# Six transformer layers in four hand-written lists: an item over five steps, and scores of even and odd heads in turn into two banks

## The chip, the cores and the metric

The kernel runs on the 8 cores of one Trainium2 chip. Each core computes one of the 8 sequences of the batch; the cores share nothing. The metric is the device time of the slowest core, in microseconds (us), as the median of several executions.

## What is computed

Each core has a sequence of 512 tokens with 128 features. Four blocks follow one another, each behind a residual and a layer norm: a memory filter (FSMN), six transformer layers with local attention, a recurrence over the 512 tokens, and a mixture of experts. The change touches the second block. Of the reference, cut to what matters there:

```python
for i in range(6):                       # DEPTH
    x = attn_layer(shift_tokens(x), Wqkv[i], q_scale[i], k_scale[i], Wo[i]) + x
    x = ffn_layer(shift_tokens(x), ln_g[i], ln_b[i], W1[i], b1[i], W2[i], b2[i]) + x
# attn_layer: 16 heads of 64; q and k are normalised, scaled and rotated; windows of 32 tokens
sim = einsum('bhwie,bhwje->bhwij', bq, bk2) * 8.0    # a window sees itself and the one before
attn = softmax(where(mask, -max, sim), -1)
out = einsum('bhwij,bhwje->bhwie', attn, bv2)
```

## The kernel before

`stage_layers` cuts the sequence into 4 units of 128 tokens. An item is a unit of a layer: 24 items, numbered layer by layer. Each of the four engines runs a list written out by hand, the bodies of the four `for s in steps()` loops. A call such as `scores(s, 1, lag=2)` works on item `s - lag`, and does nothing where there is no such item. So a pass of the loop (a step) works on several items at once, each at another place of its way. Engines run their lists in order and wait for each other by semaphores: the first call in a list whose input is not there holds everything behind it.

An item's way:

- VectorE's `shift_unit` splits the shifted x into two parts. It needs `ended` of the item four before (the same unit of the layer before).
- TensorE projects q and k in four blocks of 512 columns (`project_qk` 0 to 3, line 541, banks bankA 0 and 1 in turn) and v in two (`project_v`). ScalarE squares each q or k block (`square`, L759), VectorE rotates it (`rotate`, L1030 and L1036) and sums the squares (`squares`, `floors`). GpSimd takes the root (`root`), adds the halves of the rotation (`add`) and scales k (`norm`).
- TensorE transposes the blocks (`turn_qk`, L571, banks bankT in turn), ScalarE copies them out (`copy_qk`, L775).
- `scores(s, q)`, q from 0 to 3, holds four heads: q 0 and 2 the even heads of a half, q 1 and 3 the odd ones. It writes the mask into one bank (L605), adds the products of four heads over 64 partitions (L608), and, in units other than the first, rewrites the slots of the last window (L613, L617). q 0 and 2 use bank 0 of bankS, q 1 and 3 bank 1. VectorE takes the maximum (`maximum`, L1077) and scales it (`offset`, L1088), ScalarE takes four exponentials with sums (`exponentials`, L796), VectorE inverts the sums (`invert`, L1096). `scores` of q waits for the exponentials of q - 2.
- VectorE and GpSimd scale the probabilities (`normalise`, L481, two groups each), TensorE transposes them (`turn_p`), ScalarE copies (`copy_p`, L784), TensorE multiplies with v (`values`, two halves, L638 and L639; even heads in the lower 64 output partitions, odd heads in the upper ones), ScalarE copies (`copy_o`), TensorE projects out (`output`, L652).
- The feed-forward part: `attended`, `mean`, `centre`, `centred_square`, `variance`, `epsilon`, `ln_root`, `diagonal`, `spread`, `scaling`, `affine`, `gates`, `ups`, `gelu` (three), `hidden` (three), `ffn_output`, `ended` (L1163).

At the last unit of a layer `next_weights` splits the next layer's projection weights on ScalarE and VectorE (L815, L990). SP issues the DMAs of weights and, per item, two of v once `copy_v` is done. `class Entry` begins the recurrence for the first two units: `total`, a deviation, two norms (square, variance, root, diagonal, spread, scale) and a candidate with two tanh; its steps stand in the four lists where `entering(s)` gives a unit, in the steps behind item 20's end.

Banks are the limit of this stage: two bankA, two bankT, two bankS, bankO and bankW take all eight.

## Time and profile before

| | us |
|---|---|
| median of 3 runs | 1069.77 |
| lowest, highest | 1069.57, 1070.65 |
| the profiled execution | 1072.86 |
| its span on the slowest core (core 5) | 1071.0 |
| spans of the eight cores | 1065.7 to 1071.0 |

| core 5 | busy us | share of the span |
|---|---|---|
| TensorE (PE) | 919.5 | 86% |
| VectorE (DVE) | 863.6 | 81% |
| ScalarE (ACT) | 670.6 | 63% |
| GpSimd (POOL) | 434.2 | 41% |

The shares are means over stages with different limits: until 41 us the filter, until some 672 us the layers, then the recurrence and the experts. A busy time is the union of the instructions' spans. Matmuls are pipelined, so the time that a group holds TensorE is read from the start of its first record to the start of the next group. One fp32 matmul makes two records, a transpose one.

### The profile page before, as it was taken

To read this page: it belongs to the slowest core of one execution; us is meant where nothing else is said; L and a number is where in the kernel's file an instruction comes from. 1 tells how busy PE (TensorE), PEld (TensorE's weight loads), DVE (VectorE), ACT (ScalarE), POOL (GpSimd) and SP (SyncE) were. 2 spreads that over 40 slices of the span, in tenths; PEclk is the share of its full clock that TensorE was granted. 3 is DMA by queue.
4 is the path that set the end of the run, shared out by engine and by line. 5 is a ranking of instruction groups with operands and counts; after the bars stand their busy time and mean duration, and the time that the engine had idled before them with its cause. 6 is when DMAs were issued, how large, how long until landed. Compare 5 with 4: busy or idle time off the path is not lost. (4 is left out here: it accounts for less than half of the span.)

```text
span 1071.0 us, 37844 instructions; the slowest of 8 cores (1065.7 to 1071.0 us)
## 1 busy us (share of the span) xinstructions
PE 919.5 (86%) x14714; PEld 735.7 (69%) x14714; DVE 863.6 (81%) x3554; ACT 670.6 (63%) x2474; POOL 434.2 (41%) x366
## 2 busy tenths in 40 slices
PE   7388999999999999999999886678878877778686
PEld 3156878878887887888788675566666666666563
DVE  7288888787788878787888722799999999999765
ACT  0136878877888888788888653455455455555433
POOL 0268677766766766677767602100000000000112
PEclk9669999989999999899999979655555555555589
DMA  3202011110201121020102000100000000000000
GB/s 107 70 10 75 21 53 28 60 53 12 76 11 54 23 73 52 12 75 12 53 14 78 11 1 1 29 5 4 3 5 4 4 4 5 4 4 5 3 0 10
DMA packets 16546, 30.10 MB, mean 28 GB/s; under 512 B 4056, under 2 KB 7408, under 8 KB 16368
## 3 DMA queue, kind: packets, MB, share of 16 engines
q1 hardware_dynamic: 16368, 27.68, 9.1%
q8 instruction: 117, 1.92, 0.7%
q14 instruction: 61, 0.50, 0.2%
HBM read 21.12 MB, written 0.26 MB: 20 GB/s over the span
## 5 line engine op out<-in xcount | busy, mean ns | idle before, releaser
L1754 DVE TENSOR_SCALAR sb_rec_scaled_w<-sb_keep_lru_w,sb_rec_state 128x128 f32<-128x128 f32 x1024 | 246.5, 281 | 1.6
L796 ACT ACTIVATE sb_lay_prob<-ps_lay_bankS,sb_lay_nmax,sb_lay_rn 128x128 f32<-128x128 f32 x384 | 171.6, 468 | 2.9 <-DVE sb_lay_nmax L1088 2.4
L541 PE MATMUL ps_lay_bankA<-sb_keep_wqkv,sb_lay_xs 128*128 128x512 f32 x432 | 143.0, 442 | 26.6 <-DVE sb_keep_wqkv L990 14.8
L912 POOL TENSOR_TENSOR sb_lay_rn<-sb_lay_floor,sb_keep_power 128x8 f32<-128x8 f32 x96 | 158.0, 1646 | 6.9 <-DVE sb_lay_floor L1068 4.5
L1800 DVE TENSOR_TENSOR_SCAN sb_rec_state<-sb_rec_factor,sb_rec_state 128x2 f32<-128x2 f32 x1024 | 143.7, 160 | 12.3 <-ACT sb_rec_factor L1660 4.4
L920 POOL TENSOR_TENSOR sb_lay_rot<-sb_lay_rot,sb_lay_rotb 128x512 f32<-128x512 f32 x96 | 123.4, 1286 | 31.7 <-DVE sb_lay_rotb L1036 31.7
L608 PE MATMUL ps_lay_bankS<-sb_lay_kT,sb_lay_qT 64*128 64x128 f32 x768 | 114.8, 291 | 0.0
L608 PEld LDWEIGHTS ps_lay_bankS<-sb_lay_kT,sb_lay_qT 64*128 64x128 f32 x768 | 96.0, 193 | 27.2 <-issue 27.2
L759 ACT ACTIVATE sb_lay_sq<-ps_lay_bankA 128x512 f32<-128x512 f32 x96 | 58.3, 608 | 73.5 <-PE ps_lay_bankA L541 73.5
L481 POOL TENSOR_TENSOR sb_lay_prob<-sb_lay_prob,sb_lay_rsum 128x512 f32<-128x512 f32 x48 | 50.4, 1050 | 132.5 <-DVE sb_lay_rsum L1096 132.5
L541 PEld LDWEIGHTS ps_lay_bankA<-sb_keep_wqkv,sb_lay_xs 128*128 128x128 f32 x432 | 74.5, 200 | 40.3 <-issue 15.1
L1447 PE MATMUL ps_keep_a0even<-sb_rec_factor,sb_rec_scaled_w 128*32 128x1 f32 x2040 | 72.5, 201 | 29.5 <-ACT sb_rec_factor L1660 6.4
L1447 PE MATMUL ps_keep_a0odd<-sb_rec_factor,sb_rec_scaled_w 128*32 128x1 f32 x2048 | 73.0, 202 | 26.1 <-DVE sb_rec_scaled_w L1754 4.8
L1660 ACT ACTIVATE sb_rec_factor<-ps_keep_a0even 128x1 f32<-128x1 f32 x256 | 43.8, 171 | 74.3 <-PE ps_keep_a0even L1447 74.2
L1660 ACT ACTIVATE sb_rec_factor<-ps_keep_a0odd 128x1 f32<-128x1 f32 x256 | 43.8, 171 | 71.3 <-PE ps_keep_a0odd L1447 71.1
L1447 PEld LDWEIGHTS ps_keep_a0even<-sb_rec_factor,sb_rec_scaled_w 128*32 128x32 f32 x2040 | 51.5, 140 | 52.1 <-DVE sb_rec_scaled_w L1754 30.8
L1447 PEld LDWEIGHTS ps_keep_a0odd<-sb_rec_factor,sb_rec_scaled_w 128*32 128x32 f32 x2048 | 52.0, 141 | 48.4 <-DVE sb_rec_scaled_w L1754 33.3
L796 ACT ACTIVATION_READ_ACCUMULATOR sb_lay_prob<-ps_lay_bankS,sb_lay_nmax,sb_lay_rn 128x1 f32 x384 | 82.0, 214 | 0.0
L1077 DVE TENSOR_REDUCE sb_lay_smax<-ps_lay_bankS 128x4 f32<-128x512 f32 x96 | 65.1, 678 | 19.6 <-PE ps_lay_bankS L617 15.7
L1447 PE MATMUL ps_rec_a1odd<-sb_rec_factor,sb_rec_scaled_w 128*32 128x1 f32 x2048 | 72.3, 200 | 4.7 <-ACT sb_rec_factor L1660 4.4
L1447 PE MATMUL ps_rec_a1even<-sb_rec_factor,sb_rec_scaled_w 128*32 128x1 f32 x2040 | 72.1, 201 | 0.9 <-ACT sb_rec_factor L1660 0.5
L1730 POOL TENSOR_TENSOR sb_rec_base<-sb_keep_x,sb_keep_xn 128x256 f32<-128x256 f32 x2 | 1.7, 837 | 175.1 <-DVE sb_rec_state L1800 175.1
(348 smaller groups left out, 2231.7 us busy)
## 6 DMA issues: line engine op xcount, KB each, us to landing
sb_keep_wraw<-att_wqkv SPq DMA_DIRECT2D x36, 256.0 KB, 6.7
sb_lay_vmix<-sb_lay_vtok SPq DMA_DIRECT2D x48, 128.0 KB, 2.3
sb_lay_wo<-att_wo SPq DMA_DIRECT2D x6, 512.0 KB, 4.8
sb_lay_w<-ffn_w SPq DMA_DIRECT2D x6, 384.0 KB, 5.1
sb_keep_wraw<-moe_w SPq DMA_DIRECT2D x6, 256.0 KB, 4.5
sb_lay_w<-ffn_w SPq DMA_DIRECT2D x6, 192.0 KB, 4.9
sb_lay_scale<-att_scale SPq DMA_DIRECT2D x6, 128.0 KB, 5.9
sb_keep_lru_w<-lru_w SPq DMA_DIRECT2D x1, 576.0 KB, 7.5
```

Of the source, the lines that this page charges most:

```text
L481: eng.tensor_tensor(prob[:, heads, :], prob[:, heads, :], rsum[:, heads].unsqueeze(2).broadcast_to([P, HQ, P]), ALU.mult).then_inc(done, 1)
L541: last = pe.matmul(bank[:, :], xs[a][:, i % 2, :], wqkv[c][:, j, :], start=(n == 0), stop=(n == 2))
L608: last = pe.matmul(bank[:, k * P:(k + 1) * P], qT[rows, pair, :], kT[rows, pair, i % 2, :], start=False, stop=k == HQ - 1 and u == 0, skip ...
L759: act.activation(sq[:, j % 2, :], bankA[j % 2][:, :], ACT.Square).then_inc(sq_done, 1)
L796: last = act.activation(prob[:, place, :], bankS[q % 2][:, k * P:(k + 1) * P], ACT.Exp, bias=nmax[:, place:place + 1], scale=rn[:, i % 2, ...
L912: pool.tensor_tensor(rn[:, i % 2, j, :], floor[:, i % 2, j, :], keep["power"][:, 0:1].broadcast_to([P, HB]), ALU.pow).then_inc(rn_done, 1)
L920: pool.tensor_tensor(rot[:, i % 2, j, :], rot[:, i % 2, j, :], rotb[:, j % 2, :], ALU.add).then_inc(added, 1)
L1077: dve.tensor_reduce(smax[:, heads], bankS[q % 2][:, :].rearrange("p (h e) -> p h e", e=P), AX.X, ALU.max, negate=True).then_inc(smax_done, 1)
L1447: last = pe.matmul(out[m:m + COLS, :], weights[:, m:m + COLS], src, start=start, stop=stop, skip_group_check=True)
L1660: act.activation(factor[n][:, 1, t:t + 1], column(n, t), ACT.Sigmoid, scale=-1.0).then_inc(kept_scaled[n], 1)
L1754: dve.tensor_scalar(scaled_w[n][:, t % 2, :], w[:, W_HF[n], :], v[n][:, t:t + 1], None, ALU.mult).then_inc(kept_scaled[n], 1)
L1800: dve.tensor_tensor_scan(state[n][:, BEFORE:TO, t + 1], factor[n][:, :, t], state[n][:, V:TO + 1, t], 0.0, ALU.mult, ALU.add).then_inc(v_d ...
```

## The change

The change does three things.

1. bankS becomes one tensor of two banks. `scores(s, g)`, g 0 or 1, holds eight heads: both masks, then an even head into bank 0 and an odd head into bank 1 in turn. `maximum`, `offset` and `invert` take eight heads at once. A call of `scores` waits for all exponentials of the call before.
2. The four lists are put in another order, and each engine counts its lags by itself: VectorE works on an item at lags 0 to 4, ScalarE at 1 to 5, TensorE at 2 to 6, GpSimd at 5 to 8. `turn` waits for the same copy as before, now worked out from the order in GROUPS (`copies` and `two_before` count it).
3. The steps of `Entry` stand at lags that put TensorE's of them behind the last item, and `act_tanh` waits for the tanh of the unit before.

Of the diff, the old lists, signatures and checks that stay alike are left out:

```diff
     def act_tanh(self, act, u):
         act.wait_ge(self.cand_in, u + 1)
+        need(act, self.tn_done, u)
...
-    LAG_S, LAG_AV, LAG_WO = 1, 2, 3
+    LAST_LAG = 12
...
-        bankS = [f.ps(f"bankS{i}", [P, BANK]) for i in range(2)]
+        bankS = f.ps("bankS", [P, 2, BANK])
...
+        def entering(s, lag):
+            u = s - lag - (ITEMS - UNITS)
             return u if u in (0, 1) else None
...
-        GROUPS = [("t", 1, LAG_S), ("t", 2, LAG_S), ("p", 0, LAG_AV), ("p", 1, LAG_AV),
-                  ("t", 3, LAG_S), ("p", 2, LAG_AV), ("p", 3, LAG_AV), ("t", 0, 0)]
+        GROUPS = [("p", 1, 5), ("t", 3, 4), ("p", 2, 5), ("p", 3, 5),
+                  ("t", 0, 3), ("t", 1, 3), ("t", 2, 3), ("p", 0, 4)]
...
             def turn(i, name, j, src):
                 n = group(name, j, i)
-                need(pe, t_out, n - 1)
+                if two_before(name, j, i):
+                    pe.wait_ge(*two_before(name, j, i))
...
-            def scores(s, q, lag=LAG_S):
+            def scores(s, g, lag):
                 i = item(s, lag)
                 if i is None:
                     return
                 u = i % UNITS
-                for j in (0, 2) if q < 2 else (1, 3):
-                    pe.wait_ge(t_out, group("t", j, i) + 1)
-                need(pe, exp_done, i * NQ + q - 1)
+                for j in (g, 2 + g):
+                    pe.wait_ge(t_out, copies("t", j, i) + 1)
+                need(pe, exp_done, i * NQ + 2 * g)
                 if i == 0:
                     pe.wait_ge(keep["const_in"], 32)
-                bank = bankS[q % 2]
-                rows = slice(q % 2 * DH, (q % 2 + 1) * DH)
-                pe.matmul(bank[:, :], keep["ident16"][:, :], keep["mask"][:, min(u, 1), :], start=True, stop=False, skip_group_check=True)
+                rows = [slice(par * DH, (par + 1) * DH) for par in range(2)]
+                for par in range(2):
+                    pe.matmul(bankS[:, par, :], keep["ident16"][:, :], keep["mask"][:, min(u, 1), :], start=True, stop=False,
+                              skip_group_check=True)
                 for k in range(HQ):
-                    pair = q // 2 * HQ + k
-                    last = pe.matmul(bank[:, k * P:(k + 1) * P], qT[rows, pair, :], kT[rows, pair, i % 2, :], start=False,
-                                     stop=k == HQ - 1 and u == 0, skip_group_check=True)
+                    for par in range(2):
+                        last = pe.matmul(bankS[:, par, k * P:(k + 1) * P], qT[rows[par], g * HQ + k, :],
+                                         kT[rows[par], g * HQ + k, i % 2, :], start=False, stop=k == HQ - 1 and u == 0,
+                                         skip_group_check=True)
                 if u:
                     last_slots = lambda heads: heads.rearrange("p (k n) -> p k n", n=P)[:, :, LAST:P]
-                    pe.matmul(last_slots(bank[0:WIN, :]), keep["ident16"][:, 0:WIN], last_slots(keep["mask"][:, 1, :]), start=True,
-                              stop=False, skip_group_check=True)
+                    for par in range(2):
+                        pe.matmul(last_slots(bankS[0:WIN, par, :]), keep["ident16"][:, 0:WIN], last_slots(keep["mask"][:, 1, :]),
+                                  start=True, stop=False, skip_group_check=True)
                     for k in range(HQ):
-                        pair = q // 2 * HQ + k
-                        last = pe.matmul(bank[0:WIN, k * P + LAST:(k + 1) * P], qT[rows, pair, 0:WIN], kT[rows, pair, (i - 1) % 2, LAST:P],
-                                         start=False, stop=k == HQ - 1, skip_group_check=True)
+                        for par in range(2):
+                            last = pe.matmul(bankS[0:WIN, par, k * P + LAST:(k + 1) * P], qT[rows[par], g * HQ + k, 0:WIN],
+                                             kT[rows[par], g * HQ + k, (i - 1) % 2, LAST:P], start=False, stop=k == HQ - 1,
+                                             skip_group_check=True)
                 last.then_inc(s_ps, 1)
...
-                act.wait_ge(max_done, i * NQ + q + 1)
+                act.wait_ge(max_done, i * 2 + q // 2 + 1)
...
-                    last = act.activation(prob[:, place, :], bankS[q % 2][:, k * P:(k + 1) * P], ACT.Exp, bias=nmax[:, place:place + 1],
+                    last = act.activation(prob[:, place, :], bankS[:, q % 2, k * P:(k + 1) * P], ACT.Exp, bias=nmax[:, place:place + 1],
...
+            def maximum(s, g, lag):
+                dve.wait_ge(s_ps, i * 2 + g + 1)
+                dve.tensor_reduce(smax[:, g * 2 * HQ:(g + 1) * 2 * HQ], bankS[:, :, :].rearrange("p b (h e) -> p (b h) e", e=P), AX.X, ALU.max,
                                   negate=True).then_inc(smax_done, 1)
...
+            def offset(s, g, lag):
+                both = lambda t: t[:, g * 2 * HQ:(g + 1) * 2 * HQ].rearrange("p (b k) -> p b k", b=2)
+                dve.wait_ge(smax_done, i * 2 + g + 1)
+                dve.wait_ge(rn_done, i * NQK + g + 1)
+                dve.tensor_tensor(both(nmax), both(smax), rn[:, i % 2, g, :].rearrange("p (k b) -> p b k", b=2), ALU.mult).then_inc(max_done, 1)
...
+            def invert(s, g, lag):
+                heads = slice(g * 2 * HQ, (g + 1) * 2 * HQ)
+                dve.wait_ge(exp_done, i * NQ + 2 * g + 2)
                 dve.reciprocal(rsum[:, heads], psum[:, heads]).then_inc(rsum_done, 1)
...
             for s in steps():
+                u = entering(s, 12)
                 if u is not None:
                     pe.wait_ge(v_out, NV * ITEMS)
                     entry.pe_deviation(pe, u)
...
+                project_qk(s, 2, 3)
+                mean(s, 6)
+                scores(s, 0, 4)
+                u = entering(s, 12)
                 if u is not None:
                     entry.pe_variance(pe, 2 * u)
...
+                u = entering(s, 12)
                 if u is not None:
                     entry.pe_spread(pe, 2 * u)
...
+                turn_p(s, 1, 5)
+                turn_qk(s, 3, 4)
+                variance(s, 6)
+                values(s, 0, 5)
+                spread(s, 6)
+                project_qk(s, 3, 3)
+                turn_p(s, 2, 5)
+                gates(s, 6)
+                u = entering(s, 12)
                 if u is not None:
                     entry.pe_variance(pe, 2 * u + 1)
...
+                u = entering(s, 12)
                 if u is not None:
                     entry.pe_spread(pe, 2 * u + 1)
...
+                ups(s, 6)
+                project_v(s, 0, 3)
+                turn_p(s, 3, 5)
+                scores(s, 1, 4)
+                project_v(s, 1, 3)
+                ffn_output(s, 6)
+                turn_qk(s, 0, 3)
+                values(s, 1, 5)
+                turn_qk(s, 1, 3)
+                project_qk(s, 0, 2)
+                project_qk(s, 1, 2)
+                output(s, 5)
+                u = entering(s, 12)
                 if u is not None:
                     entry.pe_candidate(pe, u)
...
+                turn_qk(s, 2, 3)
+                turn_p(s, 0, 4)
...
             for s in steps():
+                u = entering(s, 10)
                 if u is not None:
                     entry.act_square(act, u)
+                centred_square(s, 5)
+                square(s, 2, 2)
+                copy_p(s, 1, 4)
+                copy_qk(s, 3, 3)
+                exponentials(s, 0, 3)
+                copy_o(s, 0, 4)
+                affine(s, 5)
+                square(s, 3, 2)
+                u = entering(s, 11)
+                if u is not None:
+                    entry.act_tanh_tanh(act, u)
+                u = entering(s, 10)
+                if u is not None:
                     entry.act_copy(act, u)
...
+                exponentials(s, 1, 3)
+                u = entering(s, 10)
                 if u is not None:
                     entry.act_square_x(act, u)
...
+                gelu(s, 0, 5)
+                gelu(s, 1, 5)
+                next_weights(s, (2, 3), 2)
+                gelu(s, 2, 5)
+                copy_p(s, 2, 4)
+                copy_p(s, 3, 4)
+                exponentials(s, 2, 3)
+                u = entering(s, 10)
+                if u is not None:
+                    entry.act_tanh(act, u)
+                copy_o(s, 1, 4)
+                square(s, 0, 1)
+                copy_qk(s, 0, 2)
+                copy_qk(s, 1, 2)
+                exponentials(s, 3, 3)
+                copy_qk(s, 2, 2)
+                square(s, 1, 1)
+                copy_p(s, 0, 3)
+                next_weights(s, (4, 5), 2)
+                next_weights(s, (0, 1), 1)
...
             for s in steps():
+                norm(s, 2, 6)
+                root(s, 3, 6)
+                add(s, 0, 5)
+                norm(s, 3, 6)
+                add(s, 1, 5)
+                ln_root(s, 8)
+                normalise(s, 2, 7)
+                u = entering(s, 11)
                 if u is not None:
                     entry.pool_root(pool, 2 * u)
...
+                root(s, 0, 5)
+                u = entering(s, 11)
                 if u is not None:
                     entry.pool_root(pool, 2 * u + 1)
...
+                normalise(s, 3, 7)
+                add(s, 2, 5)
+                if item(s, 5) is not None and (s - 5) % UNITS == UNITS - 1 and s - 5 + 1 < ITEMS:
+                    table_of((s - 5) // UNITS + 1)
+                add(s, 3, 5)
+                root(s, 1, 5)
+                root(s, 2, 5)
...
             for s in steps():
+                u = entering(s, 12)
+                if u is not None:
+                    entry.dve_floor(dve, 2 * u)
+                rotate(s, 0, 1)
+                normalise(s, 1, 3)
+                attended(s, 4)
+                u = entering(s, 12)
+                if u is not None:
+                    entry.dve_diag(dve, 2 * u)
+                squares(s, 0, 1)
+                centre(s, 4)
+                rotate(s, 1, 1)
+                invert(s, 1, 3)
+                maximum(s, 0, 2)
+                epsilon(s, 4)
+                offset(s, 0, 2)
+                next_weights(s, (0, 1), 1)
+                next_weights(s, (4, 5), 2)
+                diagonal(s, 4)
+                u = entering(s, 7)
                 if u is not None:
                     dve.wait_ge(x_ffn, ITEMS - UNITS + u + 1)
                     entry.dve_total(dve, u)
...
+                u = entering(s, 12)
                 if u is not None:
                     entry.dve_scale(dve, u)
...
+                floors(s, 0, 1)
+                squares(s, 1, 1)
+                u = entering(s, 12)
                 if u is not None:
                     entry.dve_floor(dve, 2 * u + 1)
...
+                scaling(s, 4)
+                floors(s, 1, 1)
+                rotate(s, 2, 1)
+                squares(s, 2, 1)
+                rotate(s, 3, 1)
+                copy_v(s, 0, 1)
+                squares(s, 3, 1)
+                floors(s, 2, 1)
+                invert(s, 0, 2)
+                hidden(s, 0, 4)
+                u = entering(s, 12)
                 if u is not None:
                     entry.dve_diag(dve, 2 * u + 1)
...
+                hidden(s, 1, 4)
+                hidden(s, 2, 4)
+                maximum(s, 1, 2)
+                floors(s, 3, 1)
+                ended(s, 4)
+                u = entering(s, 12)
                 if u is not None:
                     entry.dve_normed(dve, u)
...
+                offset(s, 1, 2)
+                if s - 0:
+                    shift_unit(s, 0)
+                copy_v(s, 1, 1)
+                next_weights(s, (2, 3), 1)
+                normalise(s, 0, 2)
```

## Rows read from the trace of the kernel before

**Rows 1.** Busy time by stretch: us, each engine's busy us (instructions), PEclk, DMA share, GB/s.

```profile
294.10:317.20 23.10, 23.10 (x227) 19.31 (x227) 18.92 (x54) 19.66 (x56) 16.24 (x14) 1.00 0.06 13
342.90:364.40 21.50, 21.50 (x201) 18.06 (x200) 17.75 (x52) 18.12 (x53) 15.71 (x14) 1.00 0.06 14
317.20:342.90 25.70, 23.79 (x227) 19.24 (x226) 23.01 (x56) 20.78 (x58) 18.54 (x15) 1.00 0.19 55
219.40:249.70 30.30, 28.39 (x227) 22.97 (x226) 23.56 (x56) 20.95 (x58) 19.06 (x15) 0.83 0.16 47
410.30:440.60 30.30, 28.39 (x227) 23.13 (x227) 23.57 (x55) 20.96 (x58) 19.15 (x15) 0.83 0.15 47
```

**Rows 2.** TensorE's waits, 200 to 600 us: line, releaser, us in total, times, longest.

```profile
PE ps_lay_bankW L660 <- DVE sb_lay_xs L1113: 3.4, 4, 0.8
PE ps_lay_bankA L541 <- DVE sb_lay_rotb L1036: 3.3, 4, 0.8
```

**Rows 3.** Timeline of TensorE: start, us, line, tiles; one call of scores.

```profile
303.93 0.38 PE L605 MATMUL ps_lay_bankS<-sb_keep_mask,sb_keep_ident 128*128 128x512 bf16 x1
304.24 1.16 PE L608 MATMUL ps_lay_bankS<-sb_lay_kT,sb_lay_qT 64*128 64x128 f32 x8
305.33 0.23 PE L613 MATMUL ps_lay_bankS<-sb_keep_mask,sb_keep_ident 128*32 128x128 bf16 x1
305.49 0.44 PE L617 MATMUL ps_lay_bankS<-sb_lay_kT,sb_lay_qT 64*32 64x32 f32 x8
305.85 0.97 PE L541 MATMUL ps_lay_bankA<-sb_keep_wqkv,sb_lay_xs 128*128 128x512 f32 x3
```

**Rows 4.** Timeline of TensorE, a call of scores of a first unit.

```profile
361.99 0.38 PE L605 MATMUL ps_lay_bankS<-sb_keep_mask,sb_keep_ident 128*128 128x512 bf16 x1
...
363.39 0.94 PE L704 MATMUL ps_lay_bankW<-sb_lay_h,sb_lay_w 128*128 128x128 f32 x6
```

**Rows 5.** Timeline of TensorE: half the values; output and a projection of another step.

```profile
309.40 0.39 PE L638 MATMUL ps_lay_bankO<-sb_lay_pT,sb_lay_vtok 128*64 128x96 f32 x4
309.61 0.27 PE L639 MATMUL ps_lay_bankO<-sb_lay_pT,sb_lay_vmix 128*64 128x32 f32 x4
...
310.67 0.66 PE L571 MATMUL ps_keep_a0even<-sb_keep_ident,sb_lay_prob 128*128 128x128 f32 x4
...
321.76 2.05 PE L652 MATMUL ps_lay_bankW<-sb_lay_oT,sb_lay_wo 128*128 128x128 f32 x16
323.57 0.94 PE L541 MATMUL ps_lay_bankA<-sb_keep_wqkv,sb_lay_xs 128*128 128x512 f32 x3
324.35 0.60 PE L571 MATMUL ps_keep_a0odd<-sb_keep_ident,sb_lay_rot 128*128 128x128 f32 x4
```

**Rows 6.** Timeline of ScalarE: a copy, then the four exponentials of a group.

```profile
279.02 0.61 ACT L775 ACTIVATE sb_lay_kT<-ps_keep_a0even 128x512 f32<-128x512 f32 x1
279.50 0.47 ACT L796 ACTIVATE sb_lay_prob<-ps_lay_bankS,sb_lay_nmax,sb_lay_rn 128x128 f32<-128x128 f32 x1
...
280.80 0.49 ACT L796 ACTIVATE sb_lay_prob<-ps_lay_bankS,sb_lay_nmax,sb_lay_rn 128x128 f32<-128x128 f32 x1
```

**Rows 7.** Groups by line, 271.2 to 317.2 us: count, busy us, mean ns, idle before.

```profile
L1036 DVE TENSOR_TENSOR sb_lay_rotb<-ps_lay_bankA,sb_lay_tab 128x256 f32<-128x256 f32 x16 | 6.0, 413 | 0.0
...
L1030 DVE TENSOR_TENSOR sb_lay_rot<-ps_lay_bankA,sb_lay_tab 128x512 f32<-128x512 f32 x8 | 5.5, 682 | 0.0
L1077 DVE TENSOR_REDUCE sb_lay_smax<-ps_lay_bankS 128x4 f32<-128x512 f32 x8 | 5.4, 679 | 1.4 <-PE ps_lay_bankS L617 1.4
...
L1096 DVE RECIPROCAL sb_lay_rsum<-sb_lay_psum 128x4 f32<-128x4 f32 x8 | 1.4, 169 | 0.1
L1088 DVE TENSOR_TENSOR sb_lay_nmax<-sb_lay_smax,sb_lay_rn 128x4 f32<-128x4 f32 x8 | 1.3, 166 | 0.0
```

**Rows 8.** Timeline of VectorE: ended of items 20, 22, 23, the norm of item 23.

```profile
601.24 0.35 DVE L1163 SCALAR_TENSOR_TENSOR sb_keep_x<-ps_lay_bankW,sb_lay_vec,sb_lay_xa 128x128 f32<-128x128 f32 x1 [0.20 <-PE ps_lay_bankW L704]
...
658.56 0.35 DVE L1163 SCALAR_TENSOR_TENSOR sb_keep_x<-ps_lay_bankW,sb_lay_vec,sb_lay_xa 128x128 f32<-128x128 f32 x1 [0.59 <-PE ps_lay_bankW L704]
...
664.10 0.29 DVE L1122 TENSOR_TENSOR sb_lay_yc<-sb_lay_xs,ps_lay_bankW 128x128 f32<-128x128 f32 x1 [0.58 <-PE ps_lay_bankW L660]
...
666.89 0.29 DVE L1144 TENSOR_TENSOR sb_lay_z<-sb_lay_yc,ps_lay_bankW 128x128 f32<-128x128 f32 x1 [0.58 <-PE ps_lay_bankW L674]
...
672.17 0.35 DVE L1163 SCALAR_TENSOR_TENSOR sb_keep_x<-ps_lay_bankW,sb_lay_vec,sb_lay_xa 128x128 f32<-128x128 f32 x1 [0.58 <-PE ps_lay_bankW L704]
```

More of the change, by code:

```diff
@@ L619, in scores, with values @@
                 last.then_inc(s_ps, 1)
-            def values(s, half, lag=LAG_AV):
+            def values(s, half, lag):
                 i = item(s, lag)
@@ L625, in values @@
                 u = i % UNITS
-                pe.wait_ge(t_out, max(group("p", 2 * half + k, i) for k in range(2)) + 1)
+                pe.wait_ge(t_out, max(copies("p", 2 * half + k, i) for k in range(2)) + 1)
                 pe.wait_ge(vmix_in[i % 2], 32 * (i // 2 + 1))
```

250 lines of the change are left out of this document (63 added, 187 removed).

## The prediction

> **What bounds the kernel now.** I read the table of busy times by stretch first. The layers run from about 41 to 672 us of a 1071 us span; the recurrence and the last stage behind them are not touched, so the whole answer lies in these 630 us. In a step of a layer (one item enters, one leaves: 23.1 us) TensorE is busy for all 23.10 us, VectorE for 18.92, ScalarE for 19.66, GpSimd for 16.24 [rows 1]. A busy TensorE can still be a waiting one, so the list of waits comes next: in 400 us TensorE waited 3.4 us for the shifted x and 3.3 for the rotation, in four pieces each, of 0.8 at most [rows 2]. So inside a layer TensorE's list is the bound and the others wait for it. A step with the first unit of a sequence takes 21.5 us; a step at the end of a layer 25.7, since VectorE then splits the next weights and is busy 23.01; two such steps took 30.3 at a granted clock of 0.83, a mean over stretches at 2.4 and 1.2 GHz [rows 1], 4.6 more. Four steps make a layer: 2 x 23.1 + 21.5 + 25.7 = 93.4 us.
>
> **What the scores cost.** One call of scores now holds TensorE from 303.93 to 305.85, 1.92 us: the mask in 0.31, eight half-height records in 1.09, the small mask in 0.16, eight small records in 0.36 [rows 3]. Each change of shape leaves a pause: the mask's 512 columns take at most 0.26 at the rate of the projections (0.78 for three, [rows 5]), I take 0.21, so some 0.1 of its 0.31 passes idle before the half-height records. Four calls: 7.7 us of 23.1. For a first unit a call takes 363.39 - 361.99 = 1.40 [rows 4], four 5.6 us.
>
> **Part 1, two banks in turn.** Per item the change makes two calls of two masks, eight heads, two small masks, eight small heads. Multiplications stay the same; half of the changes of shape go. Even heads lie in partitions 0 to 63 and odd ones in 64 to 127, so neighbours use different halves of the array's rows and write different banks. Whether two such halves run beside each other no row of before shows. The nearest rows are those of the values, where neighbours use different halves of the columns: 16 records of 96 columns and 16 of 32 take 309.40 to 310.67, 1.27 us [rows 5]. One after another, at 1.81/16 = 0.113 us for 128 columns [rows 5], they would take 16 x 0.085 + 16 x 0.045 (the small records' 0.36/8) = 2.08 us; so they do overlap, to about 0.61. For the scores I bound the factor by 0.5 and 1 and take 0.61, as the nearest row.
> One call then takes: masks 0.43 + pause 0.1 + 16 x 0.113 x 0.61 = 1.10 + pause 0.1 + small masks 0.21 + 16 small records at 0.030 x 0.61 = 0.29 + pause 0.12 = 2.35 us (2.1 at 0.5; 3.3 at 1). Two calls 4.7 against 7.7: 3.0 us less per step (1.1 to 3.5). First unit: 2 x 1.85 against 5.6: 1.9 less (0.5 to 2.3).
> The Trainium skill, TensorEngine Tiling (Array Packing), section Key Properties, says that tiles can load weights and multiply in parallel and that a change of tiling mode drains the engine. By it the factor would be near 0.5 and a step 0.25 us shorter than in my sum; the pauses of the rows agree with the drain, the parallel rows are not shown by any row yet.
> VectorE: four maxima of 0.679 become two over 1024 elements. 256 elements take 0.413, 512 take 0.682 [rows 7], so 1024 some 1.22: 2.72 becomes 2.44; two offsets and two reciprocals less, 2 x (0.17 + 0.17) = 0.7 [rows 7], of which I take 0.6. VectorE has 18.0 us of work in a step, ScalarE the same 19.7 as before.
>
> **Part 2, what the shared banks cost.** Before, bank 0 could be filled while bank 1 was emptied. Now a call of scores waits until all exponentials of the call before are done (exp_done), and nothing on TensorE passes it: projections, turns and values of other items are queued behind. The round, twice per item: scores 2.35, maximum 1.22, offset with its small neighbours about 0.25, two exponentials of 1.79 (279.50 to 281.29, [rows 6]); between them ScalarE's list has copy of o, affine, square (3 x 0.48, [rows 6]) in the first round and four copies in the second (1.9); handoffs about 0.4 a round, and in the second the offset stands behind ended, which waits for TensorE's ffn_output: 0.55. Sum: 4.7 + 2.44 + 0.5 + 7.16 + 1.44 + 1.9 + 0.8 + 0.55 = 19.5 us. That is under TensorE's step, by little.
>
> **Part 3, the lists.** TensorE's own work becomes 23.1 - 3.0 = 20.1 us. I then walked its new list for a wait. From the end of the first scores to gates TensorE has two turns (0.9), variance (0.23), half the values (1.27), spread (0.23), a projection (0.78), a turn (0.45): 3.9 us. Gates needs affine, which stands on ScalarE behind the exponentials of those scores: 0.15 + 1.22 + 0.16 + 0.15 + 1.79 + 0.48 + 0.5 + 0.15 = 4.6 us. So TensorE waits 0.7. The other waits of the list come out covered, counted in the same way: the second scores arrive 0.1 after their exponentials; output comes 0.6 after the copy of o; mean comes 1.7 after output, its x after 1.1; GpSimd, 16.2 us of work, delivers the normalised probabilities 0.5 us or more ahead of the turns. A step is 20.1 + 0.7 = 20.8 us, 2.2 less (0 at factor 1, 2.9 without the wait). A first unit: 1.9 less on paper, 1.8 taken. The end of a layer: VectorE's 23.01 becomes 22.1 and its splits stand at three places of two steps; today such a step is 2.6 us longer than the others. I take 1.8 less (0 to 2.9). The weights' DMAs on SP follow the splits as before, and those of v the copies; both have most of a step of cover.
> The lag numbers are offsets of each engine's own count; an item goes through VectorE's list in lags 0 to 4, and from shift to ended it has four steps, as before. So filling costs no further step; I put it at 0 (-5 to +5).
> **Part 4, the tail.** The entry of the recurrence (mean, root and so on for two units) moves from among the last items to behind them. Now: from the end of item 20 to that of 23, 601.24 to 672.17, 71 us with the entry inside; the last item alone takes 672.17 - 658.56 = 13.6 [rows 8]. Without the entry I give item 21 a round of the banks without the qk copies, 17, item 22 about 12.5 (a little less than the last, since its output is ready), item 23 13.6: 43. Then the entry stands bare: per unit a matmul (0.5), twice the chain from centring to scaling (664.10 to 667.18, 3.1, [rows 8]), and a matmul and two tanh with their table, which I put at 2.4: 9.1, for two 18. Sum 61, 10 less (15 less to 3 more). The added wait of tanh for the one before it is on the same engine and costs nothing.
>
> **Sum.** From the end of item 0 to that of item 20 there are 20 steps: 10 x 2.2 + 5 x 1.8 + 5 x 1.8 = 40; tail 10. 1072.9 (the profiled execution) - 50 = 1022.9. It was 3.1 us above the median of the runs, so 1020.
>
> **Rivals.** (a) The halves of rows don't overlap: a step's TensorE work falls by 1.1, the wait of 0.7 stays, 10 x 0.4 and the tail: 14 us, 1056. For it: no row shows overlap of rows. Against: the values' columns do.
> (b) The clock: the drops came at ends of layers, after the step whose TensorE is busy 23.79 of 25.7 us or 28.39 of 30.3 and so idles 1.9 [rows 1]; the new list has a wait in every step. If all five ends drop, 3 x 4.6 = 14 more: 1034.
> (c) Slower: the banks' round becomes the bound. Place: the maximum finds VectorE inside a rotation (0.682 + 2 x 0.413 = 1.5, [rows 7]) and the exponentials stand behind copies that wait for turns. If each of the two handoffs misses by 1.3 in both rounds, 19.5 + 5.2 = 24.7, 1.6 more per step, 20 steps, less the tail: 1092. It decides from 23.6 on. Against: ScalarE and VectorE have 1 to 2.8 us of spare time.
> (d) ScalarE becomes the bound. Its 19.7 us lie 1.1 under 20.8, so it ends the gain there: 20 x 1.1 = 22 less than my forecast, about 1000. The Trainium skill, TensorEngine Tiling (Array Packing), section PSUM Bottleneck, says that tiling speeds TensorE and not the emptying of PSUM; by that rule the step would end at ScalarE's 19.7.
>
> **How the numbers follow.** Forecast 1020: 0.49. (d) 0.06, (a) 0.14, (b) 0.13, (c) 0.15; no change 0.03. A measurement tells 0.2% (2 us) from no change. Faster 0.82, same 0.03, slower 0.15. The range, from ScalarE's bound to (a), 1000 to 1058, leaves out (c) and no change.
>
> **What would show it.** Right: half-height records of both halves that start within some 20 ns of each other, a call of scores near 2.35 us, steps near 20.8, TensorE waiting at gates for affine, VectorE and ScalarE busier by share, entry behind the last ended. Wrong: records 0.11 apart (a); clock 0.8 in most ends of layers (b); TensorE waiting at scores for the exponentials by microseconds in every step (c).

## The result, and the profile after

The changed kernel takes 1042.72 us (1040.94 to 1064.88), the kernel before beside it 1070.0: a ratio of 0.9739 (95% interval 0.972 to 0.9758), 27 us less, where 1020 was forecast. (One execution of the four, the 1064.88, was disturbed by a lower clock on one die and is left out of the ratio.) Profiled execution against profiled execution, as in the forecast's sum, it is 1072.9 to 1040.9: 32 us of the 50.

The table of busy times by stretch, the changed kernel, columns as in [rows 1]: a first unit, two inner steps, and three ends of layers.

```profile
326.70:347.50 20.80, 19.14 (x194) 16.06 (x192) 19.78 (x46) 17.95 (x54) 16.06 (x14) 1.00 0.06 14
257.50:278.90 21.40, 19.85 (x228) 16.81 (x226) 19.54 (x47) 18.81 (x54) 17.46 (x14) 1.00 0.36 95
278.90:301.90 23.00, 20.76 (x234) 17.13 (x234) 22.08 (x48) 19.93 (x58) 17.78 (x14) 1.00 0.06 12
391.80:415.10 23.30, 19.99 (x224) 16.45 (x223) 22.31 (x52) 19.88 (x56) 19.49 (x15) 1.00 0.20 61
301.90:326.70 24.80, 21.48 (x225) 17.47 (x224) 22.33 (x52) 19.88 (x56) 19.50 (x15) 0.93 0.19 58
210.50:236.70 26.20, 22.86 (x224) 18.70 (x223) 22.48 (x51) 20.00 (x56) 19.45 (x15) 0.87 0.18 54
```

TensorE no longer fills its step: 19.85 of 21.4 us, 20.76 of 23.0, where it was busy for all of 23.10 [rows 1]. VectorE, which has less to do, is busy for longer: 22.08 us against the 18.92 of the step with the same work in [rows 1] (a busy time includes the time in which an instruction stands still). The ends of layers differ among themselves by the granted clock: two of the five ran at 2.4 GHz throughout (23.3 us), three have a stretch at 1.2 GHz in them. The timeline of TensorE, one call of scores, answers to [rows 3]:

```profile
265.68 0.59 PE L625 MATMUL ps_lay_bankS<-sb_keep_mask,sb_keep_ident 128*128 128x512 bf16 x2
266.20 1.16 PE L629 MATMUL ps_lay_bankS<-sb_lay_kT,sb_lay_qT 64*128 64x128 f32 x16
267.30 0.29 PE L636 MATMUL ps_lay_bankS<-sb_keep_mask,sb_keep_ident 128*32 128x128 bf16 x2
267.51 0.44 PE L640 MATMUL ps_lay_bankS<-sb_lay_kT,sb_lay_qT 64*32 64x32 f32 x16
267.88 0.55 PE L591 MATMUL ps_keep_a0even<-sb_keep_ident,sb_lay_prob 128*128 128x128 f32 x3
```

267.88 - 265.68 = 2.20 us for the work of two calls of 1.92: sixteen half-height products take the 1.10 that eight took. The trace has them in pairs: the second record of a pair starts 5 to 8 ns behind the first, and the next pair 0.112 us behind this one, the distance at which the eight records of one half followed each other before. So what the change says of the scores, it does. What eats the gain stands in the list of TensorE's waits, 200 to 600 us (columns as in [rows 2]):

```profile
PE ps_lay_bankW L684 <- DVE sb_lay_xs L1144: 17.6, 16, 1.9
PE ps_lay_bankW L698 <- DVE sb_lay_diag L1167: 14.9, 18, 1.3
```

The first answers to the 3.4 us at the mean of [rows 2]; the second is new. Both releasers are small VectorE instructions. Their groups (count, busy us, mean ns, idle before), 200 to 600 us:

```profile
L1108 DVE TENSOR_REDUCE sb_lay_smax<-ps_lay_bankS 128x8 f32<-128x1024 f32 x35 | 42.5, 1215 | 12.0 <-PE ps_lay_bankS L640 11.6
L1144 DVE COPY sb_lay_xs<-sb_lay_xa 64x128 f32<-64x128 f32 x36 | 32.1, 891 | 1.2
L1167 DVE TENSOR_SCALAR sb_lay_diag<-sb_keep_ident,sb_lay_rstd 128x128 f32<-128x128 f32 x19 | 20.1, 1058 | 5.5 <-POOL sb_lay_rstd L971 5.5
```

The maximum is as forecast (1.22). The copies of 64x128 had a mean of 589 ns before, and 224 ns where nothing held them; the diagonal had 286 ns. The timeline of one step of the changed kernel shows what they stand behind:

```profile
262.55 1.67 POOL L952 TENSOR_TENSOR sb_lay_rot<-sb_lay_rot,sb_lay_rotb 128x512 f32<-128x512 f32 x1 [0.29 <-DVE sb_lay_rotb L1069]
262.98 0.28 DVE L1140 TENSOR_TENSOR sb_lay_xa<-sb_keep_x,ps_lay_bankW 128x128 f32<-128x128 f32 x1
263.30 2.00 DVE L1144 COPY sb_lay_xs<-sb_lay_xa 64x128 f32<-64x128 f32 x2
264.17 1.04 POOL L961 TENSOR_TENSOR sb_lay_rot<-sb_lay_rot,sb_lay_rn 128x512 f32<-128x512 f32 x1
265.35 0.38 PE L684 MATMUL ps_lay_bankW<-sb_lay_xs,sb_keep_mean 128*128 128x128 f32 x1 [0.91 <-DVE sb_lay_xs L1144]
```

GpSimd's addition ends at 264.22 and its weighting at 265.21; the two copies fill 263.30 to 265.30, each ending some 80 ns behind one of them. TensorE sat idle for 0.91 us until then (1.85 at the end of a layer). In the same way the diagonal of every item but the last ends 80 ns behind GpSimd's weighing of probabilities (L501), which the new list has right behind the LayerNorm's root:

```profile
269.89 1.04 POOL L501 TENSOR_TENSOR sb_lay_prob<-sb_lay_prob,sb_lay_rsum 128x512 f32<-128x512 f32 x1
269.96 1.05 DVE L1167 TENSOR_SCALAR sb_lay_diag<-sb_keep_ident,sb_lay_rstd 128x128 f32<-128x128 f32 x1 [0.53 <-POOL sb_lay_rstd L971]
```

The Trainium skill, SBUF — State Buffer, section Who interferes with whom, says that VectorE and GpSimd share a pair of SBUF ports as an exclusive lock, that copies and tensor_scalar can take it, and that whoever comes second waits for the other's whole instruction. The ends 80 ns behind agree with that; whether GpSimd's instructions are the cause is tested below (run 2).

The tail, in VectorE's timeline (answers to [rows 8]): the ends of items 20 and 23, and the recurrence's first instruction.

```profile
571.54 0.35 DVE L1194 SCALAR_TENSOR_TENSOR sb_keep_x<-ps_lay_bankW,sb_lay_vec,sb_lay_xa 128x128 f32<-128x128 f32 x1
...
619.87 0.35 DVE L1194 SCALAR_TENSOR_TENSOR sb_keep_x<-ps_lay_bankW,sb_lay_vec,sb_lay_xa 128x128 f32<-128x128 f32 x1 [1.28 <-PE ps_lay_bankW L728]
639.76 0.43 DVE L1794 TENSOR_TENSOR sb_rec_state<-sb_keep_tn 128x255 f32<-128x255 f32 x1 [4.15 <-PEq L369]
```

From the end of item 20 to that of 23 it is 48.3 us, the bare entry 19.9.

### The profile page after: what moved, and what is told of

The parts are those of the page before. It is cut to its first block and busy times, and to the rows that moved or that the text cites. A ratio compares the mean times of both kernels' runs of the same rounds, so it can differ in the third digit from the quotient of the medians.

```text
span 1039.2 us, 37606 instructions; the slowest of 8 cores (1033.7 to 1039.2 us)
## 1 busy us (share of the span) xinstructions
PE 847.8 (82%) x14714; PEld 676.6 (65%) x14714; DVE 888.6 (86%) x3410; ACT 662.8 (64%) x2474; POOL 450.7 (43%) x366
## 3 DMA queue, kind: packets, MB, share of 16 engines
q8 instruction: 117, 1.92, 0.8%
## 5 line engine op out<-in xcount | busy, mean ns | idle before, releaser
L952 POOL TENSOR_TENSOR sb_lay_rot<-sb_lay_rot,sb_lay_rotb 128x512 f32<-128x512 f32 x96 | 131.1, 1365 | 91.0 <-DVE sb_lay_rotb L1069 89.5
L944 POOL TENSOR_TENSOR sb_lay_rn<-sb_lay_floor,sb_keep_power 128x8 f32<-128x8 f32 x96 | 162.1, 1698 | 5.4 <-DVE sb_lay_floor L1101 5.4
L561 PE MATMUL ps_lay_bankA<-sb_keep_wqkv,sb_lay_xs 128*128 128x512 f32 x432 | 136.5, 434 | 21.2 <-DVE sb_keep_wqkv L1023 12.0
L1690 ACT ACTIVATE sb_rec_factor<-ps_keep_a0odd 128x1 f32<-128x1 f32 x256 | 43.8, 171 | 71.1 <-PE ps_keep_a0odd L1477 70.9
L1477 PEld LDWEIGHTS ps_keep_a0odd<-sb_rec_factor,sb_rec_scaled_w 128*32 128x32 f32 x2048 | 52.0, 141 | 48.3 <-DVE sb_rec_scaled_w L1784 33.3
L786 ACT ACTIVATE sb_lay_sq<-ps_lay_bankA 128x512 f32<-128x512 f32 x96 | 57.9, 604 | 25.6 <-PE ps_lay_bankA L561 25.6
L1063 DVE TENSOR_TENSOR sb_lay_rot<-ps_lay_bankA,sb_lay_tab 128x512 f32<-128x512 f32 x96 | 65.8, 685 | 9.6 <-ACT sb_lay_sq L786 9.6
L1108 DVE TENSOR_REDUCE sb_lay_smax<-ps_lay_bankS 128x8 f32<-128x1024 f32 x48 | 58.4, 1216 | 17.6 <-PE ps_lay_bankS L640 15.0
L1069 DVE TENSOR_TENSOR sb_lay_rotb<-ps_lay_bankA,sb_lay_tab 128x256 f32<-128x256 f32 x192 | 71.6, 415 | 0.0
L176 POOL TENSOR_TENSOR sb_rec_in_rstd<-sb_rec_in_var,sb_keep_power 128x1 f32<-128x1 f32 x4 | 2.2, 550 | 160.1 <-DVE sb_rec_in_var L172 160.1
```

The source lines that it names most:

```text
L561: last = pe.matmul(bank[:, :], xs[a][:, i % 2, :], wqkv[c][:, j, :], start=(n == 0), stop=(n == 2))
L786: act.activation(sq[:, j % 2, :], bankA[j % 2][:, :], ACT.Square).then_inc(sq_done, 1)
L944: pool.tensor_tensor(rn[:, i % 2, j, :], floor[:, i % 2, j, :], keep["power"][:, 0:1].broadcast_to([P, HB]), ALU.pow).then_inc(rn_done, 1)
L952: pool.tensor_tensor(rot[:, i % 2, j, :], rot[:, i % 2, j, :], rotb[:, j % 2, :], ALU.add).then_inc(added, 1)
L1063: dve.tensor_tensor(rot[:, i % 2, j, :].rearrange("p (h e) -> p h e", e=DH), part, cos, ALU.mult).then_inc(rot_cos, 1)
L1069: last = dve.tensor_tensor(rotb[:, j % 2, :].rearrange("p (h e) -> p h e", e=DH)[:, :, a:a + H2], part[:, :, c:c + H2], sin, ALU.mult)
```

## The experiments

The theory after the result (A): the list of TensorE is still the bound, and the missing gain is VectorE's copies and diagonal standing still behind GpSimd on TensorE's path. The rivals: (B) the shared banks or another list set the step, and a wait taken away only moves; (C) an edit of GpSimd's list delays something else. All ratios are to the kernel before, measured on the same chip in the same hour; the changed kernel stands at 0.9739. Differences from the changed kernel are of medians. The kernel before took 1070.0 us beside it and 1072.6 to 1073.6 beside the experiments, so by the ratios a gain is 2 to 4 us larger and a loss as much smaller. The edits are cut: `then_inc` and changed counts of semaphores are left out.

**1. No copies.** The shifted x is added up from x and PSUM instead of copied from xa; its one column that comes from the unit before is taken by a maximum over a single element.

```diff
-dve.tensor_tensor(xa[:, cols], x[:, cols], psWO, ALU.add)
-for part, src in halves(xa, u):
-    dve.tensor_copy(xs2[part, :], src)
+dve.tensor_reduce(xs2[hi, 0:1], xa[hi, u * P:u * P + 1], AX.X, ALU.max)
+dve.tensor_tensor(xa[:, cols], x[:, cols], psWO, ALU.add)
+dve.tensor_tensor(xs2[hi, 1:P], x[hi, 1 + u * P:(u + 1) * P], psWO[hi, 0:P - 1], ALU.add)
+dve.tensor_tensor(xs2[lo, :], x[lo, cols], psWO[lo, :], ALU.add)
```

> The shifted input of the mean is added up from x and the output's bank in PSUM by itself, in place of two SBUF copies of xa (the one column that comes from the unit before by a reduction of one element). Theory A: the copies' 976 ns each become additions with a PSUM operand of about 200 to 300 ns each, TensorE's wait for them at the mean (17.6 us between 200 and 590) mostly goes, and the kernel gains 8 to 20 us: 1021 to 1033 us. Rival B (the step is set elsewhere): VectorE gets less busy, the wait moves on and the time stays within 3 us of 1041.

Measured: 1015.84 us, 0.9464 (0.9438 to 0.949), 27 us less than the changed kernel, more than expected. Its timeline, an inner step and an end of a layer:

```profile
256.92 0.15 DVE L1143 TENSOR_REDUCE sb_lay_xs<-sb_lay_xa 64x1 f32<-64x1 f32 x1
257.11 0.29 DVE L1144 TENSOR_TENSOR sb_lay_xa<-sb_keep_x,ps_lay_bankW 128x128 f32<-128x128 f32 x1
257.43 0.29 DVE L1145 TENSOR_TENSOR sb_lay_xs<-sb_keep_x,ps_lay_bankW 64x127 f32<-64x127 f32 x1
257.75 0.28 DVE L1146 TENSOR_TENSOR sb_lay_xs<-sb_keep_x,ps_lay_bankW 64x128 f32<-64x128 f32 x1
```

```profile
251.30:271.60 20.30, 19.66 (x228) 16.79 (x227) 18.39 (x48) 18.71 (x54) 17.46 (x14) 1.00 0.34 99
209.50:231.70 22.20, 19.96 (x225) 16.42 (x222) 21.14 (x52) 19.86 (x56) 19.48 (x15) 1.00 0.23 64
```

GpSimd's addition ran beside all of these (256.37 to 258.03) and held none of them up. Steps are 1.1 us shorter each, and every end of a layer is 22.2 us at 2.4 GHz: TensorE's wait at the mean, 1.85 us long at the ends of layers in the changed kernel, where the clock fell at 219.4, 311.5 and 489.0 us within half a microsecond of its end, is down to 0.8 there.

**2. The copies left as they are, GpSimd's order changed.** A root, which had copies of 224 ns beside it in the kernel before, is put between addition and weighting.

```diff
-root(s, 3, 6)
 add(s, 0, 5)
+root(s, 3, 6)
 norm(s, 3, 6)
```

> The changed kernel with one swap in GpSimd's list alone: the 8-wide root of the fourth block goes behind the first addition of the next item, between it and the weighting that VectorE's second copy stands behind. VectorE's instructions and their order stay. Roots had VectorE copies running beside them at 224 ns in the kernel before. Theory A (the mean's input is late since its two copies stand behind GpSimd's addition and its weighting, 0.97 us each): the second copy falls to about 0.23 us, TensorE's wait at the mean (1.1 us a step) falls by 0.5 to 0.8 us, and the kernel gains 8 to 18 us: 1024 to 1034 us, with no instruction fewer. Rival G (what made the version without copies faster is something else than the standing still, as the number or the order of its additions): 1039 to 1044 us. Rival C (the weighting, later by up to 1.6 us, holds up TensorE's turn of that block): slower than 1044 us.

Measured: 1021.87 us, 0.9518 (0.9505 to 0.9532), 21 us less with no instruction fewer, a little more than expected. The timeline of its copies and GpSimd, then four steps:

```profile
257.07 1.67 POOL L952 TENSOR_TENSOR sb_lay_rot<-sb_lay_rot,sb_lay_rotb 128x512 f32<-128x512 f32 x1 [2.35 <-DVE sb_lay_rotb L1069]
257.83 1.25 DVE L1144 COPY sb_lay_xs<-sb_lay_xa 64x128 f32<-64x128 f32 x2
258.70 1.64 POOL L944 TENSOR_TENSOR sb_lay_rn<-sb_lay_floor,sb_keep_power 128x8 f32<-128x8 f32 x1
```

```profile
317.50:337.70 20.20, 19.11 (x192) 16.04 (x192) 19.17 (x46) 18.05 (x54) 15.99 (x14) 1.00 0.06 14
252.00:272.70 20.70, 19.77 (x226) 16.84 (x226) 18.81 (x48) 18.89 (x54) 17.06 (x14) 1.00 0.29 97
272.70:294.90 22.20, 20.60 (x232) 17.06 (x234) 21.28 (x47) 19.88 (x58) 17.70 (x14) 1.00 0.06 14
209.30:231.80 22.50, 19.83 (x222) 16.38 (x221) 21.55 (x51) 19.85 (x56) 19.01 (x15) 1.00 0.21 63
```

The first copy still stands behind the addition, the second runs beside the root: 1.25 us for both instead of 2.00. Of the 0.75 the inner steps get back 0.6 to 0.8, and the ends of layers lose their falls of the clock. Of items 0 to 20 every second copy runs inside a root and takes 0.22 us. This settles A for the copies: VectorE's list is as it was, and GpSimd's change takes away the second copy's meeting with the weighting, which comes a root later without a turn waiting for it.

**3. The diagonal, taken away.** The spread multiplies the identity by the root as a stationary operand of stride 0, one column read 128 times; the product is the same, and VectorE's list loses `diagonal`.

```diff
-pe.wait_ge(diag_done, i + 1)
-pe.matmul(psLN, ones, diag[:, :], start=True, stop=True)
+pe.wait_ge(rstd_done, i + 1)
+pe.matmul(psLN, rstd[:, 0:1].broadcast_to([P, P]), ident, start=True, stop=True)
```

> The changed kernel without VectorE's diagonal: the spread multiplies the identity by the root as a stationary operand of stride 0, which gives the same product, and waits for GpSimd's root itself. Nothing else moves. Theory A (VectorE's SBUF instructions stand behind GpSimd's, and TensorE waits): the wait at the spread (13.3 us between 200 and 560) goes, VectorE has some 1 us less a step, and the kernel gains 8 to 16 us: 1027 to 1035 us. Rival B (the step is set elsewhere): 1040 to 1044 us. Rival D (the stride 0 operand loads slowly): the spread's record shows it, and the gain is eaten.

Measured: 1041.44 us, 0.9696 (0.967 to 0.9722): 1 to 5 us, by the medians or by the ratios. Theory A fails for the diagonal. The spread's record takes 0.38 us as before, so rival D, a slow load, is out too. TensorE's wait at the spread is gone, and another, at gates, is there (waits, 200 to 600 us; timelines of ScalarE and TensorE):

```profile
PE ps_lay_bankW L706 <- ACT sb_lay_xn L866: 8.6, 18, 0.7
```

```profile
274.25 0.48 ACT L822 ACTIVATE sb_lay_prob<-ps_lay_bankS,sb_lay_nmax,sb_lay_rn 128x128 f32<-128x128 f32 x1
...
274.69 0.62 ACT L833 ACTIVATE sb_lay_oT<-ps_lay_bankO 128x512 f32<-128x512 f32 x1
275.17 0.52 ACT L866 ACTIVATE sb_lay_xn<-sb_lay_z,sb_lay_vec 128x128 f32<-128x128 f32 x1
...
275.74 0.49 PE L706 MATMUL ps_lay_bankW<-sb_lay_xn,sb_lay_w 128*128 128x128 f32 x2 [0.23 <-ACT sb_lay_xn L866]
```

ScalarE comes to the affine only behind the exponentials and a copy, without a pause: this queue, the forecast's "Gates needs affine", stood close behind the diagonal's delay. On top of run 1 the same edit gives 1012.76 us, 0.9432 (0.9404 to 0.9461), 3 us less; expected was:

> Both waits on blocked VectorE instructions taken away, without a move in GpSimd's list: the mean's input added up from PSUM, and no diagonal. Theory A: the gain of the first edit (to 1015.8 us) and that of the second add up, as they lie at two places of the list: 1000 to 1008 us, the inner steps of 19.7 and 20.3 us come down to 19 to 19.7. Rival B: with the first wait gone TensorE's list or ScalarE sets the step, and the second edit brings under 4 us: 1012 to 1016 us.

So here B holds: the second wait moved on. The run also speaks against VectorE as the bound: in an inner step it is busy for 18.42 of 21.28 us, 1.1 less than in the changed kernel, and the step is 0.1 us shorter.

**4. The root ahead of the weighing of probabilities,** the other way to free the diagonal.

```diff
 ln_root(s, 8)
+root(s, 0, 5)
 normalise(s, 2, 7)
-root(s, 0, 5)
```

> GpSimd's list takes the 8-wide root of item s-5 right behind the LayerNorm root, and the weighing of probabilities after it, so that VectorE's diagonal no longer meets a 1 us GpSimd instruction. Theory A (VectorE instructions that read and write SBUF alone stand still while GpSimd works, and this delays TensorE): the diagonal falls from 1059 ns to about 290 ns, TensorE's wait for it at the spread (14.9 us between 200 and 590) nearly goes, and the kernel gains 8 to 17 us: 1024 to 1033 us. Rival B (the step is set elsewhere, by the two shared banks of the scores or by the order of TensorE's list): the diagonal gets shorter too, but the wait turns up in the next group of the list and the time stays within 3 us of 1041. Rival C (the weighing, now later, delays TensorE's turns of the probabilities): slower by 3 to 10 us.

Measured: 1060.07 us, 0.9875 (0.985 to 0.9899), 17 us slower than the changed kernel (15 by the ratios): rival C, and dearer than it was priced. The diagonal is at 284 ns, but the root takes 1.64 us and the turns of the probabilities wait for the weighing behind it (waits, 200 to 600 us):

```profile
PE ps_keep_a0even L591 <- POOL sb_lay_prob L501: 26.1, 17, 1.6
PE ps_lay_bankW L684 <- DVE sb_lay_xs L1144: 17.7, 15, 1.9
PE ps_lay_bankW L698 <- DVE sb_lay_diag L1167: 2.9, 9, 0.3
```

Together with run 1 it gives 1041.31 us, 0.9698 (0.9672 to 0.9725), 25 us above run 1 alone:

> Both edits, the root first and no SBUF copies ahead of the mean. Theory A: the gains add up, as the two waits lie in different places of TensorE's list, to 16 to 36 us: 1005 to 1025 us, and the steps between layer ends come near TensorE's own work of 20 us. Rival B: 1038 to 1044 us. If the two waits cover one another, the gain is that of the better one alone.

That is a time that B had forecast, but not by B's cause: the gains don't add up since this edit has none of its own, only the later turns.

**5. Heads apart.** The lists and the two banks stay; the eight products of even heads go ahead of those of the odd, and so do the small ones of the last window.

```diff
-for k in range(HQ):
-    for par in range(2):
+for par in range(2):
+    for k in range(HQ):
```

> The changed kernel with one edit in the scores: the eight products of the even heads are issued before those of the odd heads, so that neighbours in TensorE's list use the same row half; lists, banks and instruction counts stay. If halves run beside one another only as neighbours, a call grows from 2.20 to about 3.8 us (2.20 + 1.16 + 0.44), 3.2 us a step. Theory A (TensorE's list, with waits of about 1.9 us a step in it, sets the step): part of it falls into those waits and the rest shows, 25 to 64 us slower: 1066 to 1105 us. Rival B (another engine or the banks' round sets the step and TensorE has slack): under 15 us slower, 1041 to 1056 us.

Measured: 1083.09 us, 1.0088 (1.0063 to 1.0113): 40 us slower than the changed kernel (37 by the ratios), and slower than the kernel before; that is in theory A's range and outside B's. One call, TensorE's timeline, and an end of a layer:

```profile
284.04 0.59 PE L625 MATMUL ps_lay_bankS<-sb_keep_mask,sb_keep_ident 128*128 128x512 bf16 x2
284.56 1.71 PE L629 MATMUL ps_lay_bankS<-sb_lay_kT,sb_lay_qT 64*128 64x128 f32 x16
286.20 0.29 PE L636 MATMUL ps_lay_bankS<-sb_keep_mask,sb_keep_ident 128*32 128x128 bf16 x2
286.42 0.59 PE L640 MATMUL ps_lay_bankS<-sb_lay_kT,sb_lay_qT 64*32 64x32 f32 x16
286.94 0.66 PE L591 MATMUL ps_keep_a0even<-sb_keep_ident,sb_lay_prob 128*128 128x128 f32 x4
```

```profile
418.50:445.70 27.20, 24.46 (x228) 21.02 (x227) 22.47 (x49) 20.09 (x56) 20.12 (x15) 0.87 0.18 53
```

The call takes 2.90 us, not 3.8. The expectation had two runs of eight one after another. The records show two series of eight with the old distances, but the odd heads' series starts 0.55 us behind the even heads', before those are done: the last three of one run beside the first of the other, and both take 0.55 + 1.09 = 1.64. So even here the halves run in part beside each other, and the turn-taking is worth 0.7 a call, 1.4 a step; inner steps of 21.8, 22.8 and 23.9 us against 20.8, 21.4 and 23.0 show 0.9 to 1.4 of it. The rest of the 40 us lies mostly at the ends of layers, 26.9 to 29.6 us here, each with a stretch at 1.2 GHz, and in the filling (item 0 ends at 129.2 against 122.1). What makes the clock fall at more of them stays open.

**6. The entry beside the last items again,** on top of run 1; an item's entry is spread over one step of each engine's list, one unit a step.

```diff
-u = entering(s, 12)
+u = entering(s, 7)
     entry.pe_deviation(pe, u)
...
-u = entering(s, 10)
+u = entering(s, 6)
     entry.act_square(act, u)
...
-u = entering(s, 7)
+u = entering(s, 5)
     entry.dve_total(dve, u)
```

> The version without the two SBUF copies (1015.8 us), with the LayerNorms of units 0 and 1 ahead of the recurrence put back beside the last three items, as far along an item's list as the kernel before had them, in place of behind all items. Theory A of the tail: the 19.9 us between the last item's end and the recurrence's first instruction are a chain of one instruction after another that uses no engine fully; beside the items it costs 2 to 8 us of longer steps and the kernel gains 10 to 18 us: 998 to 1006 us. Rival E: the entry's chain, some 10 us a unit, delays each of the items' chains by as much, the last three steps come back to the 22 us or more that they had in the kernel before, and the gain is under 5 us: 1011 to 1018 us.

Measured: 1005.73 us, 0.9358 (0.9327 to 0.9388), 10 us less than run 1. VectorE's timeline, ends of items 20 and 23 and the recurrence:

```profile
545.33 0.34 DVE L1194 SCALAR_TENSOR_TENSOR sb_keep_x<-ps_lay_bankW,sb_lay_vec,sb_lay_xa 128x128 f32<-128x128 f32 x1
...
604.48 0.35 DVE L1194 SCALAR_TENSOR_TENSOR sb_keep_x<-ps_lay_bankW,sb_lay_vec,sb_lay_xa 128x128 f32<-128x128 f32 x1 [0.58 <-PE ps_lay_bankW L728]
605.23 0.43 DVE L1794 TENSOR_TENSOR sb_rec_state<-sb_keep_tn 128x255 f32<-128x255 f32 x1 [0.40 <-PEq L369]
```

The items' ends take 59.2 us instead of 48.4, 10.8 more and not the 2 to 8 expected, and the bare 19.9 become 0.8. From item 20's end to the recurrence it is 59.9 us instead of 68.3, so the entry behind the items cost this tail 8.4 us. With runs 1 and 3 too:

> The three edits that gained, together on the changed kernel: the mean's input from PSUM, no diagonal, and the entry's LayerNorms beside the last items. If their gains add up (26.9, 3.1 and 10.1 us): about 1002.6 us, 1000 to 1005. If the entry's chain and the last items' share what the diagonal's removal freed: 1004 to 1007 us.

Measured: 1002.23 us, 0.9337 (0.9324 to 0.9351). The gains add up; it is the fastest version here, 40 us under the changed kernel.

**7. The edit of run 1 in the kernel before.**

> The kernel before, with the same edit as the version at 1015.8 us: the mean's input added up from PSUM in place of two SBUF copies. Theory A, that the changed lists put these copies beside GpSimd's instructions (607 to 976 ns each) and TensorE's list right behind them: the edit is worth little here, 2 to 9 us as the waits at the mean were 3.4 us in 400: 1061 to 1068 us. Rival F: the copies cost as much in the old order, and the edit gains 15 us or more here too: under 1056 us.

Measured: 1060.22 us, 0.9874 (0.985 to 0.9897), 12 us less, between the two theories. Its steps, columns as above:

```profile
333.80:355.30 21.50, 21.05 (x197) 18.06 (x200) 17.79 (x52) 18.11 (x53) 15.70 (x14) 1.00 0.06 14
263.50:286.10 22.60, 22.13 (x216) 18.88 (x218) 17.94 (x52) 19.40 (x55) 18.06 (x14) 1.00 0.29 90
286.10:309.20 23.10, 22.65 (x224) 19.33 (x227) 18.96 (x54) 19.64 (x56) 16.24 (x14) 1.00 0.06 13
217.40:242.10 24.70, 23.15 (x226) 19.37 (x228) 21.96 (x57) 20.84 (x58) 18.99 (x15) 1.00 0.19 58
```

Inner steps gain 0 to 0.3 us, against 1.1 in the changed lists. The gain is at the ends of layers, where the 25.7 and 30.3 of [rows 1] become 24.7 at 2.4 GHz, 14.6 us in all: there a copy had stood still for 2.3 us behind GpSimd's scaling of the rotary table. The tail, 75.2 us from the end of item 20 to that of 23 instead of 70.9, takes 4.3 back. Without copies on either side, a layer goes from 21.5 + 22.6 + 23.1 + 24.7 = 91.9 to 19.7 + 20.3 + 21.9 + 22.2 = 84.1 us: 7.8, five layers 39, where the forecast had 40 for the 20 steps.

## Why the prediction was right, and where it was wrong

**The sign, and the bound:** right. TensorE's list bounded the step, and shorter scores shortened it; run 5 is the test. Of the signs named, records in pairs and the entry behind the last item came, steps of 20.8 and a wait at gates did not, and VectorE's share rose (81% to 86%) because it stood still.

**Part 1, the scores:** right to a tenth. Forecast 2.35 a call and 3.0 a step, measured 2.20 and 2 x (3.84 - 2.20) = 3.3. The factor of the products was mis-sized: pairs 0.112 us apart are 0.5 and not 0.61. At 0.5 a call was to take 2.1, and a step 0.5 us less than in the sum, not the 0.25 written, which is the difference of one call. Rival (a), records 0.11 apart one by one, is out.

**Part 3, the step that failed:** "The other waits of the list come out covered ... mean comes 1.7 after output, its x after 1.1". TensorE did come to the mean 1.7 us behind output, but x came 2.6 behind it, since each copy took 0.97 us and not the 0.22 to 0.35 that it takes in the 23.10 us step of [rows 1]. (The trace of before had longer ones too: a first copy of 0.84 in the other inner step, a second of 2.31 at the ends of layers.) The copy's duration was carried from the old order into a new one, where GpSimd works at that moment; with it fell "VectorE has 18.0 us of work". The 20 steps gave 25.6 us instead of 40 (122.1 to 571.5 against 126.2 to 601.2): the ten inner ones 8 instead of 22, the five of first units 3.5 instead of 9, the five ends of layers 14 instead of 9. (23.1 - 20.8 is 2.3, not the 2.2 of the sum, 1 us in all.) Run 2 shows the copies' meeting with GpSimd as the cause: with one of the two meetings gone the 20 steps take 428.2 us, 46.8 less than before. That is more than the 40, as the kernel before had such meetings too (run 7). The wait of 0.7 at gates was there but hidden: 8.6/18 = 0.5 a step in run 3.

**Part 4, the tail:** mis-sized. 10 forecast, 3.4 measured (601.2 to 672.9 against 571.5 to 639.8): the last items took 48.4 instead of 43, the bare entry 19.9 instead of 18. **Filling** gave 4.1 where the sum had nothing, within its bounds; its cause stays open. So 4 of the 32 us came from a place that the sum had at nothing and 5 more than forecast from the ends of layers: the total hides how far the inner steps and first units fell short, and that is luck.

**Rival (b):** in part. Three of five ends of layers had a fall of the clock, costing 1.5 to 2.9 us each over 23.3, about as much in all as the two of 4.6 before; so it did not make the difference, but it went with the same wait: the falls lie at the end of TensorE's idle 1.85 us (not every such idle has one), are there in run 3, which keeps that wait, and are gone in runs 1 and 2, which shorten it. **(c)** did not occur: no wait at the scores stands in the list. **(d)** neither: in the fastest version an inner step of 20.2 us (251.6 to 271.8) has TensorE busy for 19.85 and ScalarE for 18.62.

## What to carry to other kernels

When lists are reordered, the price of a VectorE copy in SBUF is not fixed (0.22 us alone here, 0.97 and up to 2.3 behind GpSimd), nor is that of the diagonal (0.29 and 1.06): look at what GpSimd does at that time, price such an instruction at both of its durations in the trace, and let it meet a GpSimd instruction that doesn't hold it up, or give it a PSUM operand. Not every instruction in SBUF is held: the sums of squares (L1094, 128x512) took 0.67 to 0.69 us each, also those with a GpSimd addition running beside them throughout. Before a wait in a list is worth an edit, look for the one behind it: the wait at the spread was 14.9/18 = 0.8 us a step, and taking it away brought little. A chain that uses no engine fully belongs beside other work, though it slows that.
